# Partial sums of a seven-product scheme kept in PSUM, and the down projection cut into pieces between the products

## What was changed

Product 1 goes to bank `pa`, and ScalarE copies it to bank `pb`. TensorE then adds product 6 to `pb`, which gives q, product 5, which gives v, and product 3, which gives tile 12. ScalarE copies q and v to SBUF as they arise. Product 2 is added to `pa`. Product 7 has a bank of its own for each half, and product 4 is added to it. VectorE is left with two sums of a half (tiles 22 and 21). One matmul of the identity with a block of `acc` writes the whole of `pb` before the first quad, since no product opens that bank any more. The 24 down matmuls are cut into eight pieces of three, which stand between the products of both halves. Four pieces of the down work for a quad stand in each half of the next quad. The sums of raw weights move from VectorE to GpSimd, the conversions of weights are ordered in three steps, and the taking of finished down banks is moved within the VectorE stream. The number of product and down matmuls is unchanged. In the last quad the down pieces stand alone. The removed lines are left out of the diff below where they stand in the functions shown above.

```diff
-        pa, pb, pc, pd = bank[0:4]
+        pa, pb = bank[0:2]
+        p7 = bank[2:4]
...
+            def down_part(e, i, tile, part, at):
                 t = quad(e, i)
...
+                p, first, closes = i % FP, at in (0, 2), i % FP == FP - 1
+                f, n = ((0, 0), (1, 1), (0, 1), (1, 0))[tile]
+                if part == 0:
+                    if i % FP == 0 and first:
                         if isinstance(t, int) and t == 0:
                             pe.wait_ge(x1_ready, B)
                         else:
...
+                            pe.wait_ge(down_taken, e * PAIRS * 2 + i // FP * 2 - 1 + n)
+                    pe.wait_ge(hi_done, t * 4 + tile + 1)
+                else:
+                    pe.wait_ge(lo_done, t * 4 + tile + 1)
+                for k, (w, a, d) in enumerate(((dw_hi, h_hi, 0), (dw_lo, h_hi, 0), (dw_hi, h_hi, 1),
+                                               (dw_lo, h_hi, 1), (dw_hi, h_lo, 0), (dw_hi, h_lo, 1))):
+                    if k // 3 == part:
+                        last = pe.matmul(down_ps[n][d][:, :], w[:, p, f, d * P:(d + 1) * P], a[tile][:, :],
+                                         start=(i % FP == 0 and first and k in (0, 2)),
+                                         stop=(closes and not first and k >= 4), skip_group_check=True)
+                if closes and not first and part == 1:
+                    last.then_inc(down_done, 1)
+            def half(e, i, gu, between):
+                t = quad(e, i)
+                p, m = i % FP, i // FP % PAIRS
+                later = not (isinstance(t, int) and t == 0)
+                opens_pair = isinstance(e, int) and e == 0 and p == 0 and gu == 0 and i < QUADS
+                if gu == 0 and m == 0:
+                    pe.wait_ge(w_ready, e * FP + i // QUADS * FP + p + 1)
+                if opens_pair:
+                    pe.wait_ge(xblk_ready, 2 * m + 1)
+                if gu:
+                    pe.wait_ge(silu_done, t * 4 + 1)
+                elif later:
+                    pe.wait_ge(h_done, t * 4 - 3)
+                product(pa, A11, B11, p, m, gu, True).then_inc(p1_done, 1)
+                if later:
+                    pe.wait_ge(c21_done, t * 2 - 1 + gu)
+                between(0)
+                product(p7[gu], S3, T3, p, m, gu, True)
+                between(1)
+                pe.wait_ge(p1_copied, t * 2 + gu + 1)
+                product(pb, S2, T2, p, m, gu, False).then_inc(p6_done, 1)
+                product(pa, A12, B21, p, m, gu, False).then_inc(p2_done, 1)
+                between(2)
+                if opens_pair:
+                    pe.wait_ge(xblk_ready, 2 * m + 2)
+                pe.wait_ge(q_copied, t * 2 + gu + 1)
+                product(pb, S1, T1, p, m, gu, False).then_inc(p5_done, 1)
+                between(3)
+                pe.wait_ge(v_copied, t * 2 + gu + 1)
+                product(pb, S4, B22, p, m, gu, False).then_inc(p3_done, 1)
+                pe.wait_ge(c22_done, t * 2 + gu + 1)
+                product(p7[gu], A22, T4, p, m, gu, False).then_inc(p4_done, 1)
...
+                def beside_g(k):
+                    if k == 1:
+                        down_part(e, i, 0, 0, 0)
+                    if k == 2:
+                        down_part(e, i, 0, 1, 0)
+                    if k == 3:
+                        if last and i >= FP:
+                            pe.wait_ge(c21_done, 2 * quad(e, i) + 2)
+                            transpose_out(i - FP, p7[1])
+                        down_part(e, i, 3, 0, 1)
+                        down_part(e, i, 3, 1, 1)
+                def beside_u(k):
+                    if k == 0 and last and i >= FP:
+                        pe.wait_ge(y_ready, i - FP + 1)
+                    if k == 1:
+                        down_part(e, i, 1, 0, 2)
+                    if k == 2:
+                        down_part(e, i, 1, 1, 2)
+                    if k == 3:
+                        down_part(e, i, 2, 0, 3)
+                        down_part(e, i, 2, 1, 3)
+                half(e, i + 1, 0, beside_g)
+                half(e, i + 1, 1, beside_u)
...
+            pe.matmul(pb[:, :], ident[:, :], acc[:, 0, blk(0)], start=True, stop=True)
...
+            def copy_p1(t, gu):
+                act.wait_ge(p1_done, t * 2 + gu + 1)
+                if gu:
+                    act.wait_ge(silu_done, t * 4 + 3)
+                elif not (isinstance(t, int) and t == 0):
+                    act.wait_ge(h_done, t * 4 - 1)
+                act.copy(pb[:, :], pa[:, :]).then_inc(p1_copied, 1)
+            def copy_q(t, gu):
+                act.wait_ge(p6_done, t * 2 + gu + 1)
+                if gu or not (isinstance(t, int) and t == 0):
                     act.wait_ge(c21_done, t * 2 + gu)
...
+                act.copy(q_sum, pb[:, :]).then_inc(q_copied, 1)
+            def copy_v(t, gu):
+                act.wait_ge(p5_done, t * 2 + gu + 1)
+                if gu or not (isinstance(t, int) and t == 0):
+                    act.wait_ge(c22_done, t * 2 + gu)
+                act.copy(v_sum, pb[:, :]).then_inc(v_copied, 1)
...
+                t = quad(e, i) + 1
+                c, p = prep_of(e, i, last)
+                first = isinstance(e, int) and e == 0
+                copy_p1(t, 0)
+                high(3, t - 1)
+                copy_q(t, 0)
+                silu(0, t, pa, p2_done, t * 2 + 1)
+                if p is not None:
+                    w_high(c, p, 0)
+                copy_v(t, 0)
+                if last and i >= FP:
+                    copy_out(i - FP, i - FP, p7[1])
+                if p is not None:
+                    w_high(c, p, 1)
+                silu(1, t, None, c22_done, t * 2 + 1)
+                silu(2, t, pb, p3_done, t * 2 + 1)
+                copy_p1(t, 1)
+                silu(3, t, None, c21_done, t * 2 + 1)
+                if p is not None:
+                    w_sums_high(c, p)
+                if first and i == 2:
                     x_high(1, (B11, B21, B22))
+                copy_q(t, 1)
+                if first and i == 2:
+                    x_sums_high(1, 0)
+                high(0, t)
+                copy_v(t, 1)
+                if first and i == 2:
+                    x_sums_high(1, 1)
+                high(1, t)
+                high(2, t)
...
             def sum_22(t, gu, dst):
...
+                dve.wait_ge(v_copied, t * 2 + gu + 1)
+                if not (isinstance(t, int) and t == 0):
+                    if gu:
+                        dve.wait_ge(h_done, t * 4 - 2)
+                    else:
+                        dve.wait_ge(lo_done, t * 4 - 2)
+                dve.tensor_tensor(dst, v_sum, p7[gu][:, :], ALU.add).then_inc(c22_done, 1)
             def sum_21(t, gu, dst):
...
+                dve.wait_ge(p4_done, t * 2 + gu + 1)
+                if not (isinstance(t, int) and t == 0):
+                    if gu:
+                        dve.wait_ge(h_done, t * 4)
+                    else:
+                        dve.wait_ge(lo_done, t * 4)
+                dve.tensor_tensor(dst, q_sum, p7[gu][:, :], ALU.add).then_inc(c21_done, 1)
+            def hidden(tile, t, u, count, value):
+                dve.wait_ge(count, value)
+                dve.wait_ge(silu_done, t * 4 + tile + 1)
+                dve.tensor_tensor(g_tile(tile), u, g_tile(tile), ALU.mult).then_inc(h_done, 1)
...
+                t = quad(e, i) + 1
+                c, p = prep_of(e, i, last)
+                first = isinstance(e, int) and e == 0
+                last_hidden(t - 1)
+                if i == FP:
+                    take(e * PAIRS * 2 + 2, 1, e)
+                if i == 0 and not first:
+                    take(e * PAIRS * 2, 3, e - 1)
+                sum_22(t, 0, g_tile(1))
+                sum_21(t, 0, g_tile(3))
+                if i % FP == FP - 1:
+                    take(e * PAIRS * 2 + i // FP * 2 + 1, i // FP * 2, e)
+                if p is not None:
+                    w_low(dve, c, p)
+                hidden(0, t, pa[:, :], p2_done, t * 2 + 2)
+                if p is not None:
+                    w_sums_low(dve, c, p)
+                if first and i == 2:
+                    x_low(1)
+                    x_sums_low(1, 0)
                 sum_22(t, 1, u_sum[0])
+                hidden(1, t, u_sum[0], c22_done, t * 2 + 2)
+                if first and i == 2:
+                    x_sums_low(1, 1)
+                hidden(2, t, pb[:, :], p3_done, t * 2 + 2)
...
+            def slot(e, i, last):
                 t = quad(e, i)
...
+                low(1, t)
+                low(2, t)
+                low(3, t)
+                c, p = prep_of(e, i, last)
+                if p is not None:
+                    w_sums(pool, c)
+                if isinstance(e, int) and e == 0 and i == 2:
+                    pool.wait_ge(w_ready, FP)
+                    x_sums(pool, 1)
+                if not (last and i == QUADS - 1):
+                    low(0, t + 1)
```

(200 more changed lines are left out.)

106 lines of the change are left out of this document (26 added, 80 removed).

## What the kernel has to compute

```python
x = x + softmax((x + embed[stage]) @ key.T) @ key            # per batch element
g = einsum('bsd,edf->ebsf', x, Wg); u = einsum('bsd,edf->ebsf', x, Wu)   # E = 8, F = 1024
expert = einsum('be,ebsd->bsd', gates, einsum('ebsf,efd->ebsd', silu(g) * u, Wd))
shared = einsum('bsf,fd->bsd', silu(x @ Sg) * (x @ Su), Sd)
x = x + (1 - sg) * expert + sg * shared
```

## Baseline

| what | before |
|---|---|
| median of 3 runs | 1225.27 us (1224.95 to 1230.35) |
| profiled execution | 1225.7 us, span 1224.0 us |
| TensorE matmul busy | 1183.7 us, 97%, 5026 matmuls |
| VectorE busy | 931.0 us, 76% |
| ScalarE busy | 547.1 us, 45% |
| GpSimd busy | 440.8 us, 36% |
| granted TensorE clock | 0.995 |

### Its profile

The page is one execution under the profiler, slowest core; times in us unless marked ns, Lnnn a source line. Parts: engine busy times, 40 slices in busy tenths (PEclk is TensorE's granted clock), DMA queues, the critical chain, the costliest instruction groups (busy, mean ns, idle before and its releaser), DMA issues.

```text
span 1224.0 us, 16385 instructions
## 1 busy us (share of the span) xinstructions
PE 1183.7 (97%) x5026; PEld 919.1 (75%) x5026; DVE 931.0 (76%) x1454; ACT 547.1 (45%) x903; POOL 440.8 (36%) x327
## 2 busy tenths in 40 slices
PE   9699999999999999999999999999999999999997
PEld 8577777777777777777777777777777777777776
DVE  4788688768877878678867887687768887788655
ACT  4554354435443435344534444354435453445333
POOL 3734333333333333333333333332333333333323
PEclk9899999999999999999999999999999999999999
DMA  7110010001010001000100100010001010000001
GB/s 199 46 33 27 1 53 26 27 1 46 8 52 0 26 27 52 0 26 26 39 13 0 51 27 26 0 51 27 26 0 40 13 52 0 26 26 26 1 18 52
DMA packets 56189, 36.31 MB, mean 30 GB/s; under 512 B 3442, under 2 KB 55922, under 8 KB 56130
## 3 DMA queue, kind: packets, MB, share of 16 engines
q1 hardware_dynamic: 55776, 34.88, 9.7%
q0 software_dynamic: 352, 0.82, 0.4%
q10 hardware_dynamic: 2, 0.00, 0.0%
HBM read 33.59 MB, written 2.10 MB: 29 GB/s over the span
## 4 chain that ended last, share of the span: by engine, by line
PE 71%; DVE 17%; issue 7%; ACT 2%; POOL 1%; DMA 1%; DVEq 1%; SPq 0%; ACTq 0%
PE bank L336 40%; PE bank L387 19%; PE bank L391 10%; DVE gate L681 4%; DVE sums L671 3%; DVE g_odd L681 2%; DVE sums L660 1%; DVE sums L654 1%; PE bank L328 1%; DVE w_raw L221 1%; DMA kn<-in_fside_BxSxS 1%; DVE uw_lo L229 1%; ACT sums L510 1%; DVE xb_lo L647 0%; DVE acc L711 0%
## 5 line engine op out<-in xcount | busy, mean ns | idle before, releaser
L799 POOL TENSOR_TENSOR h_lo<-gate,h_hi 128x512 fp32r<-128x512 f32 x252 | 343.8, 1376 | 746.0 <-ACT h_hi L527 746.0
L336 PE MATMUL bank<-xb_lo,uw_hi 128*128 128x512 f32 x1008 | 417.1, 414 | 29.5 <-DVE xb_lo L647 8.4
L336 PE MATMUL bank<-xb_hi,uw_hi 128*128 128x512 f32 x1008 | 394.9, 392 | 0.0
L336 PE MATMUL bank<-xb_hi,uw_lo 128*128 128x512 f32 x1008 | 394.6, 391 | 0.0
L336 PEld LDWEIGHTS bank<-xb_lo,uw_hi 128*128 128x128 f32 x1008 | 189.3, 188 | 144.1 <-DVE sums L671 38.7
L527 ACT CAST h_hi<-gate 128x512 fp32r<-128x512 f32 x252 | 155.9, 622 | 235.7 <-DVE gate L681 227.4
L387 PE MATMUL bank<-h_hi,dw_hi 128*128 128x512 f32 x576 | 225.0, 391 | 0.2 <-ACT h_hi L527 0.2
L387 PE MATMUL bank<-h_hi,dw_lo 128*128 128x512 f32 x576 | 224.7, 390 | 0.0
L336 PEld LDWEIGHTS bank<-xb_hi,uw_lo 128*128 128x128 f32 x1008 | 189.7, 188 | 41.8
L336 PEld LDWEIGHTS bank<-xb_hi,uw_hi 128*128 128x128 f32 x1008 | 190.1, 189 | 30.4
L654 DVE TENSOR_TENSOR sums<-sums,bank 128x512 f32<-128x512 f32 x144 | 98.7, 686 | 147.9 <-PE bank L336 102.0
(11 more groups left out here) (83 smaller groups left out, 922.9 us busy)
## 6 DMA issues: line engine op xcount, KB each, us to landing
w_raw<-in_L_cond_Wg SPq DMA_DIRECT2D x64, 128.0 KB, 2.2
w_raw<-in_L_cond_Wu SPq DMA_DIRECT2D x64, 128.0 KB, 2.4
d_raw<-in_L_cond_Wd SPq DMA_DIRECT2D x32, 256.0 KB, 3.0
xn<-in_x SPq DMA_DIRECT2D x8, 256.0 KB, 8.4
kn<-in_fside_BxSxS SPq DMA_DIRECT2D x8, 256.0 KB, 8.7
w_raw<-in_L_cond_Sg SPq DMA_DIRECT2D x8, 128.0 KB, 2.3
w_raw<-in_L_cond_Su SPq DMA_DIRECT2D x8, 128.0 KB, 2.5
d_raw<-in_L_cond_Sd SPq DMA_DIRECT2D x4, 256.0 KB, 3.2
```

The costliest lines, as they stand in the source:

```text
L336: last = pe.matmul(ps[:, :], w[p][:, left, gu, :], a[m][:, right, :], start=(begin and k == 0), stop=(k == 2), skip_group_check=True)
L799: pool.tensor_tensor(h_lo[tile][:, :], g_tile(tile, i), h_hi[tile][:, :].bitcast(F32), ALU.subtract).then_inc(lo_done, 1)
```

## Forecast, written ahead of the run

TensorE was taken to bound the expert stretch, with gaps from banks awaiting VectorE's sums. Savings of 64 x 0.5 + 8 x 1.2 = 42 us, plus start-up, gave 1225 - 43 = 1182 us, range 1163 to 1205 us.

## Timing with the edit

Change in run time: -6.4%.

The changed kernel takes 1148.36 us (median of four runs, 1147.46 to 1150.01) against 1226.57 us for the kernel before beside it. The ratio is 0.936, with a 95% interval of 0.9334 to 0.9386: 78 us less. The forecast was 1182 us, with 1163 as its lower end.

What follows compares the result with a forecast made beforehand.

Steps and rivals of the forecast that it cites:

- The bound: Expert stretch: TensorE bounds the kernel, one matmul each 0.227 us, 15.0 us a quad, with gaps of some 70 us.
- The step that failed: Waits left after the change: 0.2 us in an ordinary quad, 1.5 us at a loop edge, so 42 us saved.
- The two remnants: Waits kept on TensorE: 0.2 us in an ordinary quad and 1.5 us at a loop edge.
- The loss itself: Kernel before: 0.7 us lost in an ordinary quad, 2.75 us at a loop edge, some 70 us over 72 quads.
- The start and the end: Outside the steady quads: the start-up may give 1 to 3 us more through its smaller first wait.
- the tight place: Turn from up to gate: product with silu, conversion and copy of product 1 must end within four pieces, 2.7 us.
- The feared outcome: Every half: ScalarE's late copy of product 1 adds 0.4 us, 58 us in all, giving 1240 us; chance of slower 0.06.

## Afterwards

### Why the prediction was wrong in its size, and what the change does

**The bound was read rightly.** The prediction took TensorE's pace of 0.227 us a matmul as the floor, 15.0 us a quad, and found about 1 us a quad above it, some 70 us in all, in banks that wait for VectorE's sums. Quads 1 to 71 went from 1139.7 to 1067.6 us: 72.0 us, as much as it had found.

**The step that failed is what I left of that loss.** The prediction kept 0.2 us of wait in each ordinary quad and 1.5 us at each loop edge, and so 42 of the 70 us as gain. Measured were zero and zero: a quad takes 14.97 us, and the chain of TensorE's work has no break at a loop edge. The two remnants come to 64 x 0.2 + 8 x 1.5 = 25 us, three quarters of the 34 us of the miss.

**The loss itself was read a little low.** The prediction put 0.7 us on an ordinary quad and 2.75 us on a loop edge, which adds up to 67 us and not to 72.0. The 0.7 us came from a quad of 15.73 us that began at 588.40 us, the end of the matmul before, and ended at 604.13 us, the start of a matmul. From start to start it runs from 588.24 to 604.13 us, 15.89 us, so about 0.9 us was lost:

```profile
588.24 0.39 PE L387 MATMUL bank<-h_hi,dw_hi 128*128 128x512 f32 x1
```

The full 0.9 us would add up to more than 72.0 us. But the trace has seven loop edges of 17.7 to 17.9 us, not eight, and the changed kernel itself loses a few us at 115 us. The shortfall of the two terms makes 5 us more of the miss. The start and the end gave 3.7 us together where 1 us was in the sum.

**In an ordinary quad** the tight place was said to be the turn from up to gate: a product with silu, a conversion and the copy of product 1, against four pieces' time. The timeline of the changed kernel has it (start us, us; L586 is the conversion, L560 the copy of product 1, and the matmul opens product 6):

```profile
565.43 1.22 ACT L586 CAST h_hi<-gate 128x512 fp32r<-128x512 f32 x2 [1.69 <-DVE gate L750]
566.63 0.57 ACT L560 COPY bank<-bank 128x512 f32<-128x512 f32 x1
...
567.71 0.39 PE L349 MATMUL bank<-xb_lo,uw_hi 128*128 128x512 f32 x1
```

The two conversions end about 0.1 us behind product 1. The copy begins at 566.63 and ends at 567.20 us, and product 6 starts at 567.71 us, on time behind a piece that ran meanwhile. So 0.51 us of room are left, where I had put 0.2 us of wait.

**At a loop edge** I carried over 1.5 of the 1.63 us of issue that the old chain had there. That time stood in the chain only because TensorE then waited for VectorE's first sum of the next iteration, which started at 585.11 us:

```profile
585.11 0.69 DVE L654 TENSOR_TENSOR sums<-sums,bank 128x512 f32<-128x512 f32 x1 [1.86 <-PE bank L336]
...
585.85 0.50 PE L336 MATMUL bank<-xb_lo,uw_hi 128*128 128x512 f32 x1 [0.88 <-DVE sums L654]
```

In the changed kernel no such wait appears at the edge, at 550.7 us: the chain there is matmuls alone.

**The feared outcome**, a late copy of product 1 in every half, didn't come: TensorE waited for that copy once, 0.5 us.

**The main cause is the two parts together; neither gives the gain alone.**

| sums | down work | VectorE's weight preparation | time |
|---|---|---|---|
| VectorE | one block | as before | 1226.6 us |
| VectorE | pieces | as before | 1310.6 us |
| VectorE | pieces | as changed | 1220.4 us |
| PSUM | one block | as changed | 1451.9 us |
| PSUM | pieces | as before | 1187.0 us |
| PSUM | pieces | as changed | 1148.4 us |

- The pieces pay for the handovers. A sum in PSUM passes one bank from TensorE to ScalarE and back three times in a half. With the down work in one block these returns are bare, and a quad takes 19.20 us; between pieces it takes 14.97 us. That is worth 303.5 us once the sums are in PSUM.
- The PSUM sums pay for VectorE. With pieces, and VectorE making five sums a half, its weight preparation stands in front of a sum that frees a bank, and the quads that prepare weights take 16.66 us each, 1220.4 us in all. Six sums fewer a quad bring VectorE from 13.49 busy us in such a quad to 8.63 us in one of 14.97 us, no product waits for a sum of tile 12 any more, and the time goes to 1148.4 us. That is 72 us. It is shown for this order of VectorE's work; no other order was tried with its five sums.
- Where the preparation stands is worth 38.6 us with PSUM sums and 90 us without, part of the 90 through the clock. Moving the weight sums to GpSimd by itself is worth nothing (1149.0 us with them back on VectorE).

The window of such a quad in the changed kernel gives us, then busy us (instructions) of TensorE, its weight loads, VectorE, ScalarE and GpSimd, then the granted clock, the DMA share and GB/s:

```profile
555.63:570.60 14.97, 14.97 (x68) 12.40 (x67) 8.63 (x11) 10.25 (x17) 8.51 (x9) 1.00 0.18 53
```

The Trainium skill, in the page Perfetto Trace Analysis, section "Identifying the Most-Contended Engine", holds that the busy share of matmuls doesn't show how near a kernel is to its limit, and points to the busy share of weight loads. The traces agree: at 97% matmul busy before, 6% of the time could still go, and the share of weight loads rose from 75 to 81%.

The page PSUM — Partial Sum Buffer of the Trainium skill, section "The four PSUM rules", says that ScalarE's writes leave the has_written bits alone (a bit for each place in a bank, by which a matmul without the start flag adds or overwrites), and that a matmul without the start flag adds to ScalarE's data where an earlier matmul had set the bit. The whole-bank matmul of the identity is that earlier one here, and it ran once for the 144 copies into the bank. No run left it out, so its need isn't shown here.

### What to carry to other kernels

When an accumulator has to pass between engines, count the independent work of the bottleneck engine between each handover and its return, and cut a neighbouring block into pieces of that size. Before cutting such a block, look for what it hides on the other engines: here it hid 5 us of weight preparation, and cutting it alone cost 84 us in waits and in clock. When the waits that hold a stretch open are gone in the new order, a remnant needs a reason of its own: here the right price was zero. Check the room that the next engine has, buffer by buffer. And take both ends of a distance from one view of the profile: a start from one and an end from another cost 0.16 us a quad here.

### What was not expected of the hardware

A wait costs TensorE more than its length in the view: the matmul behind one lasts 0.50 us instead of 0.39, and the next starts 0.34 us after it instead of 0.23 (657.41 and 657.75 us in the run with the preparation back in one block). The view also counts a wait from the modelled end of the matmul before, 0.16 us behind the point at which the next one would have started. So these waits of 0.83 us cost 0.83 + 0.16 + 0.11 = 1.10 us each, as the quads of 16.1 us show.

The clock can also fall behind a wait. In the run with the pieces alone TensorE waited 3.57 us, and the windows then give a granted clock of 0.50, the lower level of 1.2 GHz, for the next 3 us (a window, with the columns of the last one above):

```profile
639.70:642.69 2.99, 2.99 (x9) 2.32 (x7) 0.74 (x2) 1.19 (x3) 0.00 (x0) 0.50 0.80 215
```

Matmuls then start 0.43 us apart instead of 0.227 us. A wait of 2.32 us that ended at 444.54 us in the same run was followed by 0.50 too, one of 2.35 us that ended at 603.15 us by 1.00. Over its span that run had a mean clock of 0.964, where the changed kernel had 0.999.

ScalarE's copy from one PSUM bank to another took 570 ns for 128 x 512 elements, and the copies from PSUM to SBUF 589 ns, so an accumulator seeded in PSUM costs no more than a drained one.
